# Attention's second score pass: the turned mask is added by VectorE instead of by a TensorE product

### Which function is being tuned?

```python
scores = jnp.einsum('bghnd,bgsd->bghns', query, key) / D_HEAD ** 0.5
scores = jnp.where(mask, scores, jnp.finfo(scores.dtype).min)
attention = jax.nn.softmax(scores, axis=-1)
out = jnp.einsum('bghns,bgsd->bghnd', attention, value)
out = out.transpose(0, 3, 1, 2, 4).reshape(b, n, D_MODEL)
return out @ w_out.T
```

### What does the change do?

The mask product of the second pass goes, and with it `start`/`stop` of the pair. VectorE adds the turned mask (the same tile, broadcast over the four heads) to the bank and writes ET; ScalarE takes the exponentials from ET to ET. The bank is free after VectorE's addition, so what waited for `probs` on the bank's account now waits for `less_masked`.

```diff
# ScalarE
-                    if s >= 4:
-                        act.wait_ge(av_mm, s - 3)
-                    act.wait_ge(less_mm, s + 1)
-                    a.activation(ET[:, s % 4, :, :], bank[:, LESS_RING[s % 2], :], ACT.Exp,
+                    act.wait_ge(less_masked, s + 1)
+                    a.activation(ET[:, s % 4, :, :], ET[:, s % 4, :, :], ACT.Exp,
                                  scale=DH ** -0.5).then_inc(probs, 1)
# VectorE
+            def masked_less(s):
+                dve.wait_ge(less_mm, s + 1)
+                if s >= 4:
+                    dve.wait_ge(av_mm, s - 3)
+                v.tensor_tensor(ET[:, s % 4, :, :], bank[:, LESS_RING[s % 2], :].rearrange("p (j n) -> p j n", j=HPG),
+                                never[:, 1, :].unsqueeze(1).broadcast_to([P, HPG, S]), ALU.add).then_inc(less_masked, 1)
...
                     if s and max_ahead(s - 1):
                         row_maxima(*max_ahead(s - 1))
+                    masked_less(s)
                     if max_turn(s) is not None:
                         maxima_low(max_turn(s))
# TensorE, scores_less_max
                 if s >= 2:
-                    pe.wait_ge(probs, s - 1)
+                    pe.wait_ge(less_masked, s - 1)
...
-                mm(o, ident_bf[:], never[:, 1, :].unsqueeze(1).broadcast_to([P, HPG, S]), stop=False)
-                mm(o, kst[attn_rows, b % HELD, gr // 2, gr % 2, :], qst[attn_rows, b % HELD, gr // 2, :], False, True).then_inc(less_mm, 1)
+                mm(o, kst[attn_rows, b % HELD, gr // 2, gr % 2, :], qst[attn_rows, b % HELD, gr // 2, :]).then_inc(less_mm, 1)
# TensorE, turned_input (m == MIXED + 1) and experts_in (m == MIXED)
-                    pe.wait_ge(probs, STEPS)
+                    pe.wait_ge(less_masked, STEPS)
```

More of the change, by code:

```diff
@@ L236, in flamingo_kernel @@
         score_mm, row_max, mT_mm, mT_high, mT_low = (sem(n) for n in ("score_mm", "row_max", "mT_mm", "mT_high", "mT_low"))
-        less_mm, probs, av_mm = (sem(n) for n in ("less_mm", "probs", "av_mm"))
+        less_mm, less_masked, probs, av_mm = (sem(n) for n in ("less_mm", "less_masked", "probs", "av_mm"))
         inv_den, att_set, aT_mm, aT_high, aT_low, o_mm = (
```

### What does the profiler show before the change?

The page is one execution under the profiler, slowest core; times in us unless marked ns, Lnnn a source line. Parts: engine busy times, 40 slices in busy tenths (PEclk is TensorE's granted clock), DMA queues, the critical chain, the costliest instruction groups (busy, mean ns, idle before and its releaser), DMA issues.

```text
span 473.3 us, 6831 instructions
## 1 busy us (share of the span) xinstructions
PE 424.9 (90%) x2352; PEld 331.1 (70%) x2352; DVE 268.4 (57%) x801; ACT 138.6 (29%) x278; POOL 127.8 (27%) x168
## 2 busy tenths in 40 slices
PE   5687988976889897899989999998999999899996
PEld 2444544434589786798878897786877888678884
DVE  3779999997774845524544346344454243454542
ACT  3443354421334313322332222131231231111110
POOL 2564653744562306788400000000000000000000
PEclk9989999997999998999999999999999999999999
DMA  6795212100113436554622041100200000000001
GB/s 204 231 374 169 63 46 82 30 0 1 32 69 102 151 118 212 176 155 132 197 68 78 27 150 42 54 27 28 74 0 26 0 24 0 24 1 1 22 24 44
DMA packets 21986, 38.54 MB, mean 81 GB/s; under 512 B 5801, under 2 KB 9641, under 8 KB 21057
## 3 DMA queue, kind: packets, MB, share of 16 engines
q1 hardware_dynamic: 19888, 31.10, 20.5%
q0 software_dynamic: 1776, 6.95, 4.3%
q10 hardware_dynamic: 288, 0.07, 0.1%
HBM read 25.29 MB, written 8.39 MB: 71 GB/s over the span
## 4 chain that ended last, share of the span: by engine, by line
PE 61%; DVE 24%; issue 6%; SPq 3%; DMA 3%; ACT 2%; POOL 1%; DVEq 0%; ACTq 0%; POOLq 0%
PE bank L1224 56%; PE bank L1234 3%; SPq L417 2%; DVE mx L1023 2%; DVE less L887 2%; DVE delay_terms L916 2%; DVE less L874 2%; DVE wts L899 2%; DVE expc L890 1%; DVE vsum L893 1%; DVE top L881 1%; DVE top L871 1%; DVE X L921 1%; DVE delay_terms L908 1%; DVE bn L854 1%
## 5 line engine op out<-in xcount | busy, mean ns | idle before, releaser
L1023 DVE TENSOR_REDUCE mx<-bank 128x4 f32<-128x512 f32 x64 | 43.6, 688 | 52.7 <-PE bank L1224 52.5
L1224 PEld LDWEIGHTS bank<-vx,ET 128*128 128x128 f32 x512 | 67.3, 192 | 4.4
L1224 PE MATMUL bank<-vx,ET 128*128 128x119 f32 x512 | 67.0, 272 | 0.0
L792 ACT ACTIVATE ET<-bank 128x512 f32<-128x512 f32 x64 | 38.2, 596 | 85.0 <-PE bank L1224 85.0
L499 POOL TENSOR_TENSOR var_eps<-mv,eps 128x1 f32<-128x1 f32 x8 | 1.5, 189 | 198.7 <-DVE mv L838 198.7
L1224 PE MATMUL bank<-never,ident_bf 128*128 128x512 bf16 x128 | 50.3, 393 | 4.7 <-DVE mx L1023 3.8
L1224 PE MATMUL bank<-MA,qp 128*128 128x512 f32 x192 | 50.7, 411 | 1.7 <-DVE X L1112 1.7
L1224 PE MATMUL bank<-MB,WQ 128*128 128x512 f32 x192 | 48.7, 402 | 1.7 <-DVE WQ L842 1.5
L1224 PEld LDWEIGHTS bank<-MA,qp 128*128 128x128 f32 x192 | 35.7, 194 | 9.3 <-DVE X L1112 2.5
L1224 PEld LDWEIGHTS bank<-MB,WQ 128*128 128x128 f32 x192 | 35.0, 188 | 10.2 <-DVE WQ L842 3.0
L1224 PE MATMUL bank<-qst,kst 100*128 100x512 f32 x64 | 37.8, 591 | 0.0
(11 more groups left out here) (148 smaller groups left out, 736.5 us busy)
## 6 DMA issues: line engine op xcount, KB each, us to landing
qst<-q_turn SPq DMA_DIRECT2D x96, 64.0 KB, 2.0
ctx_s<-in_ctx SPq DMA_DIRECT2D x16, 256.0 KB, 2.9
q_turn<-qp SPq DMA_DIRECT2D x4, 1024.0 KB, 4.1
kst<-k_turn SPq DMA_DIRECT2D x96, 32.0 KB, 1.8
X<-in_x SPq DMA_DIRECT2D x8, 256.0 KB, 3.9
spectra<-spectra SPq DMA_DIRECT2D x16, 128.0 KB, 2.4
k_turn<-kp SPq DMA_DIRECT2D x4, 512.0 KB, 3.5
raw<-in_moe_a POOLq DMA_DIRECT2D x8, 256.0 KB, 3.6
```

The costliest lines, as they stand in the source:

```text
L792: a.activation(ET[:, s % 4, :, :], bank[:, LESS_RING[s % 2], :], ACT.Exp, scale=DH ** -0.5).then_inc(probs, 1)
L1023: v.reduce_max(mx[:, b % 2, :, r, 2 * half:2 * half + 2].rearrange("p e j -> p j e"), max_bank(b, n).rearrange("p (j e s) -> p j e s", j=2 ...
L1224: return t.matmul(o, l, r, start=start, stop=stop)
```

### How fast was the old version?

| what | value |
|---|---|
| time, median of 3 (lowest to highest) | 475.4 us (475.13 to 475.6) |
| the profiled execution's own time | 475.4 us |
| its span | 473.3 us |
| busy in the span: PE, DVE, ACT | 424.9 us (90%), 268.4 us (57%), 138.6 us (29%) |
| from 230 to 410 us: PE, DVE, ACT | 171.48, 77.68, 47.44 us of 180 |
| granted TensorE clock from 190 to 410 us | 1.00 |

### Faster or slower?

The kernel now needs 1.7% more time.

The change made the kernel slower: 483.8 us (median of 4, 482.46 to 484.36) against 475.5 us before, ratio 1.017, 95% interval 1.014 to 1.019. The forecast was 468.4 us.

The account below looks back on a forecast made before the run. The prediction took TensorE to bound the stretch where the change acts. Its terms: 475.4 - 13.5 (mask matmuls) + 4 (mixed steps) + 2.5 (light steps), about 468.4 us, range 463.5 to 473.0.

Parts of the forecast that it names:

- The saving: 64 x 0.21 = 13.5 us: Second pass, all 64 steps: removing one 512-column mask matmul per step saves about 0.21 us each, 13.5 us, all on the path.
- TensorE's waits as a small sum: From 230 to 410 us: TensorE's waits for other engines total some 10 us, over half at the row maxima's turn.
- About seven places at the mixed rounds' borders: Last and first step of a round: low part of experts' turned rows late, some 0.6 us each, 4 us in all.
- Nothing else in the mixed rounds: Mixed steps: the sum held no loss there beyond the 4 us for about seven places.
- For the probabilities themselves this is free: All 64 steps: VectorE's added 0.68 us does not delay the probabilities, as value products come two steps later; no cost.
- 2.5 us for VectorE's longer order: Light steps of the first rounds: one more VectorE operation lengthens the reduction wait before the turn, 2.5 us given back.
- 2.3 us long: Light steps of the first rounds: each taken as 2.3 us, with three or four VectorE operations becoming four or five.
- VectorE setting the pace in half of all steps: Slower case: 32 steps lose the whole 0.68 us, 21.8 us against 13.5, giving 483.7 us; slower had chance 0.08.
- two score banks give slack: Attention steps: slack of two score banks speaks against VectorE's queue setting the pace; no size of its own.

### Why the kernel became slower where it was forecast faster

The main cause: an operation put early into an engine's order holds up all that stands behind it, and TensorE waits for exactly those operations. The attention runs in 64 steps; call the eight steps of one batch a round, light in rounds 0 to 3 and mixed with the experts of earlier batches in rounds 4 to 7. TensorE's stops in the 64 steps rose from 10.4 to 26.0 us, all of them for VectorE, and behind three of the stops its granted clock fell to half. With the same work, and in rounds 4 to 7 the addition moved behind the operations that TensorE needs in three of eight steps (with one small exponential of the router moved ahead on ScalarE), the kernel took 472.1 us instead of 483.8, faster than before the change (ratio 0.989 against 1.017). The Trainium skill, "PSUM — Partial Sum Buffer", section "Engine vs sequencer instructions", states that the queues of ScalarE and VectorE are strict FIFO; the traces agree: VectorE idled 2.29 us at an addition whose scores were not there yet, while the choice of the experts behind it had its input for the last 1.5 us of them.

Point by point, in the 64 steps, which became 7.3 us longer (218.5 to 225.8 us):

1. *The saving: 64 x 0.21 = 13.5 us, "all on the path".* The price of a matmul was right, though half of the 0.47 us that it was read from is 0.235 and not 0.21 (64 of them are 15.0 us). The path was wrong. With the mask product out and nothing in its place (the saving alone), the steps gained 9.15 us and the kernel came to 467.3 us: 37 steps gained 0.24 us each, the other 26 together 0.27 us. Another 4.7 us went into longer stops, as TensorE arrives earlier at a wait that ends when it did. The forecast had counted TensorE's waits as a small sum (10 us, as they are) and not in how many steps one would stand.
2. *About seven places at the mixed rounds' borders, where TensorE needs the low part of the experts' turned rows, lose 0.6 us each, 4 us.* Right in kind and nearly in size: the six places at the three borders between mixed rounds lost 3.4 us against the saving alone, 0.2 to 0.75 us each.
3. *Nothing else in the mixed rounds.* This step failed, by 7.7 us, and it turned the sign. Behind the addition of step 2 stand the choice of the experts, the addition of the experts' result to X, and TensorE's next input projection, which waits for X and did so before (0.84 us in each of two places, 1.90, 1.90 and 1.99 us in three places now). These places lost 6.1 us, about half of it by the half clock behind two of the stops, and two steps of round 4 lost most of the rest. The forecast looked for stops in front of the experts' second projection only. Behind step 2 the new operation costs not just its 0.68 us: it waits for TensorE's scores, and in round 7, where no reduction stands ahead to wait anyway, VectorE stood 2.29 us at one place for this. With the mask product out, an operation of 0.81 us that nobody waits for, put where the addition stands, cost 13.4 us over the saving alone when it waited for those scores and 8.6 us when it did not.
4. *"For the probabilities themselves this is free, since the value products come two steps later."* True of the value products, false of ScalarE. Its exponential now waits for VectorE, and in rounds 0 to 3 ScalarE's high parts of the coming inputs stand behind it; VectorE's low parts, the next reduction and TensorE follow from those. The light rounds lost 5.4 us against the saving alone, where the forecast had estimated 2.5 us for VectorE's longer order. That order alone cost 1.7 us there (with an operation aside that nobody waits for). Taking the exponential behind the high parts, on top of the later additions, gave back 3.7 us (467.9 us in all). The light steps are also not 2.3 us long, as the forecast has it, but 3.1 on average (99.08 us for 32).

The sum with the measured terms: -9.15 + 3.4 + 7.7 + 5.4 = +7.3 us, as measured; the terms are taken from these same steps, so that the sum closes by their choice. The forecast gave slower an 8% chance, by VectorE setting the pace in half of all steps, at 483.7 us. That this is almost the measured time is luck: the loss came from fewer places with larger losses. That two score banks give slack was no argument, since what was late was not the scores: TensorE stopped for the maxima, for the low parts of the experts' turned rows (WQ) and of the router's input (qp), and for X, and never for a score bank.

The clock has a large share in this. The granted clock stood at half, 1.2 GHz, in three stretches of the changed attention in which it was full before. What one costs is seen in the two kernels with the operation aside: behind stops of 2.02 and 2.03 us the same products of round 6 took 5.90 us at the full clock and 7.49 us with a stretch at half. By these 1.6 us an estimate for the three is 5 of the 16.5 us that the steps lost against the saving alone; the longer stops (26.0 us against 15.1) are 10.9 of them. The other two kernels fit: with the additions later the steps lost 6.8 us against the saving alone, 5.0 of them in stops, with one such stretch; with the exponentials later too they lost 3.2 us, all in stops, with none. What stays open is why the clock fell behind some stops and not behind others as long.

### What carries over to other kernels?

Before moving work to an idle engine, list what stands behind the new operation in that engine's program order, who waits for it, and what the new operation itself waits for; do the same for every engine whose operation now waits for it. An engine at 57% with one in-order queue is not free time: the same addition cost 11 us in one place and 1.3 us a few operations later, with one small exponential moved ahead on ScalarE (rounds 4 to 7). A long stop of TensorE can cost twice, as here, once as the wait and again as a stretch at half the clock behind it. A saving on the busiest engine counts in those steps alone where no other wait ends the step.

### What did the runs show of the hardware?

The granted clock fell behind three of the longer stops of TensorE. The changed kernel's windows (PE, PEld, DVE, ACT and POOL busy, granted clock, DMA share, GB/s):

```profile
320.00:323.20 3.20, 1.30 (x9) 0.96 (x9) 2.97 (x15) 0.35 (x1) 0.00 (x0) 1.00 0.28 92
323.20:326.60 3.40, 3.40 (x12) 2.50 (x11) 1.21 (x3) 1.12 (x2) 0.00 (x0) 0.50 0.02 5
...
388.00:391.40 3.40, 1.41 (x11) 1.13 (x10) 3.11 (x16) 0.35 (x1) 0.00 (x0) 1.00 0.00 0
391.40:394.90 3.50, 3.50 (x13) 2.95 (x12) 1.08 (x3) 1.39 (x3) 0.00 (x0) 0.51 0.20 75
```

TensorE was busy 1.30 of 3.20 us and 1.41 of 3.40 us, with stops of 1.90 and 1.99 us, and then worked at 1.2 GHz without a pause: six products that take 1.66 us at 2.4 GHz took 2.42 and 2.50 us. A third stretch follows a stop of 1.84 us, from 193.5 to 197.0 us. So these waits were paid a second time behind their ends. Not every such stop did this: behind one of 1.84 us that ended at 242.45 us and one of 1.90 us that ended at 359.01 us the clock stayed at 1.00. With the addition and the exponentials in their later places, where no stop from 184 to 392 us is longer than 1.57 us, the clock is at 1.00 throughout that stretch.

ScalarE's exponential took 632 ns from the SBUF tile and 596 ns from the bank, 36 ns more. The Trainium skill, "VectorE: DVE Perf Modes", section "The TRN2 errata — SBUF-src ops pay a fixed extra latency per instruction", gives ScalarE 224 fixed cycles from SBUF and 172 from PSUM at 1.2 GHz; an estimate from that page is 43 ns more, and the trace agrees in kind. No run isolates what this cost the steps.
